# Loading the next table words between the two products of a plane

**Trace summary.** One profiled execution on the slowest core, in us unless ns is written; L12 is line 12 of the kernel. 1 busy time (PEld: TensorE's weight loads), 2 busy tenths in 40 slices (PEclk: granted clock), 3 DMA queues, 4 the chain that ended last, 5 costly groups with the idle time before them and its releaser, 6 DMA issues. The chain is left out here.

```text
span 15338.1 us, 310230 instructions
## 1 busy us (share of the span) xinstructions
PE 11036.3 (72%) x66977; PEld 8456.3 (55%) x66978; DVE 12219.0 (80%) x7176; ACT 5998.9 (39%) x9083; POOL 8365.9 (55%) x3107
## 2 busy tenths in 40 slices
PE   5887656764677777777777777777777777777764
PEld 2444334543565666666656665665666566566553
DVE  5554368887889888888988888898888888888873
ACT  1222123332444444444444444444444444444430
POOL 0000066551667666666766676676566666666740
PEclk9988855555899899999999999999999999999987
DMA  3334366553011100100110010111001100100129
GB/s 108 95 121 126 116 153 167 165 161 106 18 40 32 31 30 29 32 29 31 44 32 29 29 32 29 32 34 43 29 31 32 31 30 29 32 30 29 39 51 261
DMA packets 782562, 964.91 MB, mean 63 GB/s; under 512 B 264781, under 2 KB 709086, under 8 KB 773726
## 3 DMA queue, kind: packets, MB, share of 16 engines
q1 hardware_dynamic: 647658, 796.60, 18.1%
q10 hardware_dynamic: 134772, 166.98, 3.6%
HBM read 545.49 MB, written 417.93 MB: 63 GB/s over the span
## 5 line engine op out<-in xcount | busy, mean ns | idle before, releaser
L1304 POOL TENSOR_TENSOR c_part<-c_hx,c_hy x1536 | 4700.4, 3066 | 2896.8 <-DVE c_vol L1339 2896.8
L1417 PE MATMUL c_acc<-c_ident,c_prod_a 128*128 128x128 f32 x25725 | 3626.7, 297 | 2475.0 <-DVE c_prod_a L1358 2462.7
L1417 PEld LDWEIGHTS c_acc<-c_ident,c_prod_a 128*128 128x128 f32 x25725 | 3116.7, 153 | 3219.4 <-DVE c_prod_a L1358 3198.2
L1358 DVE TENSOR_TENSOR c_prod_a<-c_coef,c_patch 128x1920 f32 (+3 forms) x2052 | 3744.5, 1825 | 732.4 <-PE c_acc L1417 330.8
L1339 DVE TENSOR_TENSOR c_vol<-c_vol,c_part x1536 | 3032.0, 1974 | 757.6 <-issue 587.4
L1117 ACT ACTIVATE c_coef<-c_vol x2052 | 1253.0, 611 | 5318.7 <-DVE c_prod_b L1358 4822.8
L1358 DVE TENSOR_TENSOR c_prod_b<-c_coef,c_patch 128x1536 f32 (+3 forms) x2052 | 3172.3, 1546 | 1.2 <-PE c_acc L1417 0.7
L1417 PE MATMUL c_acc<-c_ident,c_prod_b 128*128 128x128 f32 x21540 | 2977.0, 290 | 72.8 <-DVE c_prod_b L1358 40.1
L1417 PEld LDWEIGHTS c_acc<-c_ident,c_prod_b 128*128 128x128 f32 x21540 | 2612.1, 151 | 229.0 <-DVE c_prod_b L1358 193.9
L1452 PE MATMUL c_acc<-c_zero_x,c_zero_w 128*128 128x384 bf16 x10260 | 2115.4, 339 | 174.7 <-issue 171.9
L1267 POOL TENSOR_TENSOR c_hx<-c_hx,c_om x576 | 1751.3, 3068 | 31.7 <-issue 18.1
(11 more groups left out here) (188 smaller groups left out, 6901.6 us busy)
## 6 DMA issues: line engine op xcount, KB each, us to landing
c_patch<-v_d SPq DMA_DIRECT2D x432, 424.0 KB, 3.9
om_d<-b_omst SPq DMA_DIRECT2D x144, 864.0 KB, 5.6
c_om<-om_d ACTq DMA_DIRECT2D x192, 648.0 KB
b_raw<-x_d SPq DMA_DIRECT2D x576, 192.0 KB, 3.9
v_d<-a_zero SPq DMA_DIRECT2D x36, 2448.0 KB, 20.8
v_d<-a_zero SPq DMA_DIRECT2D x32, 1296.0 KB, 20.9
a_xh<-in_x SPq DMA_DIRECT2D x64, 576.0 KB
x_d<-a_tmp SPq DMA_DIRECT2D x64, 576.0 KB, 7.4
```

Of the source, the lines that this page charges most:

```text
L1304: nc.gpsimd.tensor_tensor(dst, *hats_of(src, wy, wx), ALU.mult).then_inc(part_ready, 1)
L1358: nc.vector.tensor_tensor(out[:, 0:n * CCOL].rearrange("p (s x c) -> p s x c", s=n, c=GC), cf.rearrange("p (s x) -> p s x", x=BLK).unsquee ...
L1417: last = nc.tensor.matmul(acc[:, at + j * P:at + (j + 1) * P], prod[:, s * CCOL + j * P:s * CCOL + (j + 1) * P], ident[:], is_transpose=Tr ...
```

**Old kernel.**

| | before |
|---|---|
| median of 3 runs | 15324.5 us |
| profiled execution, its own time | 15340.33 us |
| its span | 15338.1 us |
| VectorE busy | 12219.0 us (80%), 7176 instructions |
| TensorE busy | 11036.3 us (72%) |
| GpSimd busy | 8365.9 us (55%) |
| ScalarE busy | 5998.9 us (39%) |
| additions, line 1339 | 1536 of 1974 ns mean, 757.6 us idle ahead of them |
| first products, line 1358 | 2052 of 1825 ns mean, 732.4 us idle ahead of them |
| second products, line 1358 | 2052 of 1546 ns mean, 1.2 us idle ahead of them |

**Reference program.**

```python
def _bilinear(v, px, py, H, W, b_idx, g_idx):
    x0, y0 = jnp.floor(px), jnp.floor(py)
    ...
    for dy, wy in ((0, 1.0 - wy1), (1, wy1)):
        for dx, wx in ((0, 1.0 - wx1), (1, wx1)):
            ...
            g = v[b_idx, yc, xc, g_idx]
            out = out + g * (wy * wx * valid)[..., None]
    return out
...
for ky in range(3):
    for kx in range(3):
        px = base_x + (kx - 1 + off[..., k, 0])
        py = base_y + (ky - 1 + off[..., k, 1])
        samp = _bilinear(value, px, py, H, W, b_idx, g_idx)
        out = out + samp * mask[..., k][..., None]
        k += 1
out = out.reshape(B, H, W, C) @ Wo
x = x + out.transpose(0, 3, 1, 2)
```

**Change tried.** The product no longer loads its own word. VectorE's sequencer loads the word of the next plane (`plane_next`) after the first product of a plane is issued and ahead of the wait for the second; within the eight interleaved rounds the word of the next tap follows in the same place. The product starts with a register move from `plane_next`. At the head of a step the first plane's word is loaded where the plane index is set, and the first tap's word ahead of the eight rounds. The words of a step are now 24 apart in the ring, where they were 21, and GpSimd clears the ring once at the start.

```diff
-WORD_RING = 8
+WORD_RING, WORD_ROW = 8, 24
...
             def add():
 
                 done = now(dve, a_reg)
-                word = fetch(dve, tap_word, now(dve, tap_at, WORD_RING * NWORD - 1), TAPMAX)
+                word = now(dve, tap_word, TAPMAX)
...
+            def next_tap():
+
+                dve.reg_load(tap_word, words[:, bass.ds(now(dve, tap_at, WORD_RING * WORD_ROW - 1), 1)])
+
+            def next_plane():
+
+                dve.reg_load(plane_next, words[:, bass.ds(now(dve, plane_at, WORD_RING * WORD_ROW - 1), 1)])
+                dve.reg_add(plane_at, plane_at, 1)
+
+            def product(ahead=False):
 
                 q = now(dve, q_reg)
-                word = fetch(dve, plane_word, now(dve, plane_at, WORD_RING * NWORD - 1), PLANEMAX)
+                dve.reg_mov(plane_word, plane_next)
+                word = now(dve, plane_word, PLANEMAX)
...
                     piece(prod_a, 0, (n + 1) // 2, a_ready)
+                    next_plane()
+                    if ahead:
+                        next_tap()
                     dve.wait_ge(b_free, q)
                     piece(prod_b, (n + 1) // 2, n // 2, b_ready)
 
                 split(dve, s_n, MINS, SHIFTS, pieces)
-                for r, n in ((q_reg, 1), (plane_at, 1), (row_reg, 1), (patch_at, PROW), (left, -1)):
+                for r, n in ((q_reg, 1), (row_reg, 1), (patch_at, PROW), (left, -1)):
                     dve.reg_add(r, r, n)
...
                         hold(dve, first_ready, now(dve, k_reg))
+                        next_tap()
                         with dve.Fori(0, ADDS) as x:
                             add()
                             with dve.If(now(dve, left, NTV) > 0):
-                                product()
+                                product(True)
+                            with dve.Else():
+                                next_tap()
+                                dve.sem_inc(spare, 1)
...
-                        dve.reg_mov(plane_at, now(dve, words_at, (WORD_RING - 1) * NWORD) + WORD_T)
+                        dve.reg_mov(plane_at, now(dve, words_at, (WORD_RING - 1) * WORD_ROW) + WORD_T)
+                        next_plane()
```

More of the change, by code:

```diff
@@ L986, in stage_c @@
         par = room.sb("par", [1, BG * NPAR], I32)
-        words = room.sb("words", [1, WORD_RING * NWORD], I32)
+        words = room.sb("words", [1, WORD_RING * WORD_ROW], I32)
         bias = room.sb("bias", [P, 2, 2 * TAPS])
@@ L1098, in _ @@
             hold(act, tables_in, 48)
-            hold(act, cleared, 4)
+            hold(act, cleared, 5)
             h_reg, c_reg, q_reg = counter(act, "act_step"), counter(act, "act_chunk"), counter(act, "act_plane")
@@ L1108, in load_om @@
                               om_d[:, bass.ds(c, 1)].rearrange("q a p k x -> p (a q) (k x)")).then_inc(om_in, 16)
-                act.dma_start(words[:, bass.ds((c & (WORD_RING - 1)) * NWORD, NWORD)], word_d[bass.ds(c, 1)]).then_inc(om_in, 16)
+                act.dma_start(words[:, bass.ds((c & (WORD_RING - 1)) * WORD_ROW, NWORD)], word_d[bass.ds(c, 1)]).then_inc(om_in, 16)
                 act.dma_start(bias[:, bass.ds(c & 1, 1)].rearrange("p a n -> p (a n)"),
@@ L1235, in _ @@
             nc.gpsimd.memset(vol[:], 0.0).then_inc(cleared, 1)
+            nc.gpsimd.memset(words[:], 0).then_inc(cleared, 1)
             pool.sem_inc(part_ready, PARTS_AHEAD)
@@ L1274, in _ @@
                         hold(pool, masked, k * K2 + (K2 + 1))
-                        pool.reg_mov(tap_at, (c & (WORD_RING - 1)) * NWORD)
+                        pool.reg_mov(tap_at, (c & (WORD_RING - 1)) * WORD_ROW)
                         def hats_of(src, wy, wx):
@@ L1279, in hats_of @@
                                     hy[:, bass.ds(src, wy * BLK)].rearrange("p (s x) -> p s x", x=BLK).unsqueeze(2).to_broadcast([P, wy, wx, BLK]))
-                        word = fetch(pool, word_reg, now(pool, tap_at, WORD_RING * NWORD - 1), TAPMAX)
+                        word = fetch(pool, word_reg, now(pool, tap_at, WORD_RING * WORD_ROW - 1), TAPMAX)
                         def place(shape):
@@ L1315, in _ @@
             dve.sem_inc(tap_done, TAPS_AHEAD)
-            dve.wait_ge(cleared, 4)
+            dve.wait_ge(cleared, 5)
             hold(dve, tables_in, 48)
@@ L1322, in _ @@
             tap_at, tap_word, plane_word = (counter(dve, f"dve_{n}") for n in ("tap_at", "tap_word", "plane_word"))
+            plane_next = counter(dve, "dve_plane_next")
             base_reg, words_at = counter(dve, "vol_base"), counter(dve, "dve_words")
@@ L1343, in add @@
                 dve.reg_add(tap_at, tap_at, 1)
-            def product():
+            def next_tap():
[4 more added lines that the diff above has]
+            def product(ahead=False):
                 q = now(dve, q_reg)
-                word = fetch(dve, plane_word, now(dve, plane_at, WORD_RING * NWORD - 1), PLANEMAX)
+                dve.reg_mov(plane_word, plane_next)
+                word = now(dve, plane_word, PLANEMAX)
                 s_lo, s_n = dve.snap(word >> 4), dve.snap(word & 15)
@@ L1384, in _ @@
                         dve.reg_mov(base_reg, ((now(dve, k_reg) + 1) & 1) * VOL)
-                        dve.reg_mov(tap_at, now(dve, words_at, (WORD_RING - 1) * NWORD) + 1)
+                        dve.reg_mov(tap_at, now(dve, words_at, (WORD_RING - 1) * WORD_ROW) + 1)
                         hold(dve, first_ready, now(dve, k_reg))
+                        next_tap()
                         with dve.Fori(0, ADDS) as x:
@@ L1400, in _ @@
                         dve.reg_mov(fresh, nx + ny - 2)
-                    dve.reg_mov(words_at, ((bg * NBLK + i * 2 + half + 1) & (WORD_RING - 1)) * NWORD)
+                    dve.reg_mov(words_at, ((bg * NBLK + i * 2 + half + 1) & (WORD_RING - 1)) * WORD_ROW)
             with dve.Fori(0, now(dve, left, NTV)) as t:
@@ L1408, in _ @@
             pe.sem_inc(b_free, 1)
-            pe.wait_ge(cleared, 4)
+            pe.wait_ge(cleared, 5)
             hold(pe, tables_in, 48)
@@ L1439, in _ @@
                         with pe.Fori(0, ny * nx) as e:
-                            pe.reg_mov(plane_at, (c & (WORD_RING - 1)) * NWORD + WORD_T)
+                            pe.reg_mov(plane_at, (c & (WORD_RING - 1)) * WORD_ROW + WORD_T)
                             with pe.Fori(0, nt) as t:
                                 q = now(pe, q_reg)
-                                word = fetch(pe, word_reg, now(pe, plane_at, WORD_RING * NWORD - 1), PLANEMAX)
+                                word = fetch(pe, word_reg, now(pe, plane_at, WORD_RING * WORD_ROW - 1), PLANEMAX)
                                 def pieces(n):
```

**Effect.** Change in run time: +1.4%.

The changed kernel takes 15549.2 us, median of 4 runs (15543.82 to 15558.83), where the kernel before took 15331.69 us beside it: the ratio is 1.0138, 95% interval [1.0126, 1.015], some 217 us slower. The profiled execution has a span of 15556.9 us. First, four lines of its page: the busy time of VectorE, the queue that carries instructions, and the groups of the additions and the first products. The columns are those of the page.

A forecast was written before the change was run, and what follows sets the result against it. VectorE was taken to set the pace, its sequencer at the small windows opening a step. Terms of -85, +95, +55 and some -35 us gave +30 us: 15355 us, with 15200 to 15450 us holding it 8 times in 10.

The forecast's parts named there:

- the sequencer stands still for a load wherever it is placed: Small windows opening a step: a load blocks the sequencer anywhere, so moving it leaves the 4.25 us cycle as it is.
- The rival of the forecast: Sequencer-paced cycles: load doesn't block, up to 0.64 us leave each; about 15150 us; chance of faster by over 0.2%: 0.30.
- the added move and register add lengthen the paced round by 0.1 us: Sequencer-paced cycle, addition to addition: the added move and second register add lengthen it by an estimated 0.1 us.
- the first product is issued earlier: After its addition: -85 us where VectorE takes over the pace; products late for other reasons give back some 35 us.
- the longer round: Sequencer-paced cycles: three times 0.1 us a step, +55 us.
- The gap of 0.44 us ahead of the fourth product: Where the cycle passes from the sequencer's pace to VectorE's, once a step: should go, -85 us over 192 steps.
- the head pays 0.5 us a step: Head of each step: first plane's load, 0.32 us, with address and register add about 0.5 us; +95 us over 192 steps.
- a word loaded sooner doesn't help in the tail: Tail, products without an addition: the first product waits for TensorE to empty its buffer, so an earlier word gains nothing.

**Why the prediction missed.**

The measured time, 15549.2 us against 15331.7 us before, is 194 us above the forecast of 15355 us and 99 us above the upper end of the range. The side was right (slower was the likeliest of the three), the size was not.

The main cause was in no term of my sum. The change writes its loads into every one of the seven forms of the product, in the rounds (the eight additions of a step, each with a product) and in the tail (the products that are left), and VectorE's group loop grows from 259 to 308 instructions. On the jump back to the start of the group loop, 31 times, the sequencer then stands still for 4.3 us (133 us in all) while instructions are fetched: the instruction queue moved 257 packets instead of 101. Three runs show that the length does it. The kernel before with 46 instructions that never run took 15506.59 us, ratio 1.0117, with the same 257 packets. The changed kernel with the tail's loads undone, 289 instructions, still had 257 packets and 15540.27 us; cut to 275 instructions with the same rounds it had 102 packets and took 15353.31 us, ratio 1.0012. Between these two, 187 us apart, the heads (from the last product of a step to the next addition) at boundaries between groups lost 154 us, 140 us of it standstills, and the other heads, whose code the cut made simpler, 43 us; the rounds took 5 us more. That 15353 us is near my forecast is luck: this kernel has cheaper heads than the one I forecast.

Point by point:

- That the sequencer stands still for a load wherever it is placed, and that moving it leaves the round as it is: this held. In the trace after, the register instruction behind a load begins when the load of about 0.31 us has ended (a load at 8162.029 us took 0.303, and the next record is at 8162.366), in the new place as in the old. With the tap's load moved alone the round that the sequencer paces took 4.45 us instead of 4.25, most of the growth being the jump of the next point, and the kernel 1.0016 of before. The rival of the forecast, a load that runs beside the issue of the second product and a time of 15150 us, is refuted by this. Its price also did not follow from its loads: two of them less in three rounds a step would be 369 us. The round read took 4.25 us for 3.97 us of work, so that at most 0.28 us a round, some 160 us in three rounds of 192 steps, could go, and that is near what the 15150 us has.
- That the added move and register add lengthen the paced round by 0.1 us: too little. 4.25 became 4.55 us in the rounds compared. I had left out the jump over the new branch for rounds without a product, some 0.17 us by the records between the product's last register instruction and the loop's (0.13 us apart before, 0.30 after), and the address work in front of the loads.
- That the first product is issued earlier, -85 us at the fourth product of a step and -35 us elsewhere, less 55 us for the longer round, a net of -65 us: the rounds as a whole came out at -48 us, 8318.5 to 8270.3 us, and that this is near is luck. In 190 steps the idle time ahead of first products in the rounds fell by 122 us (250 to 128 us), about the 120 us of the sum, but not in the place named. The gap of 0.44 us ahead of the fourth product, which should go, is 0.48 us in the step read in the trace after, and is now ended by ScalarE's copy; on average over the steps it went from 0.16 to 0.17 us.

```profile
8175.94 2.16 DVE L1370 TENSOR_TENSOR c_prod_a<-c_coef,c_patch 128x1920 f32 x1 [0.48 <-ACT c_coef L1117]
```

- The longer round, priced at 55 us in that sum, cost three times as much: the idle time ahead of the additions within the rounds grew by 163 us (102 to 265 us). What made up for it was in no term: the additions of the rounds took 96 us less (2989 to 2894 us). Additions overlapped GpSimd's work for 1306 us before and 1204 us after; those wholly beside it took 2.7 us on average in both traces, those beside none of it 1.5 us. As the windows of the two kinds differ too, this speaks for the overlap as the reason and does not show it.
- That the head pays 0.5 us a step, +95 us: of this size, but low. One step that I had read went from 3.06 to 3.60 us; the 159 heads away from boundaries grew by 0.68 us on average, 108 us. With the load added to the head of the kernel before alone, heads grew by 0.44 us and the kernel took 15405.16 us, ratio 1.0048. The other 0.24 us of a head were not taken apart.
- That a word loaded sooner doesn't help in the tail, which waits for TensorE: it held. Tails went from 2026.5 to 2040.2 us, and with the tail's loads put back the kernel changed by 9 us.

So the sum of the terms I had, with their measured sizes, is -48 for the rounds, 14 for the tails, 108 for the heads, and 14 for the heads at boundaries without the 126 us that the standstills add: about 88 us, or 15420 us, inside the range given. The step that failed is that I priced what the change executes and not what it makes the code weigh. The view of DMA queues by kind, read around a group boundary, would have shown that nothing was fetched there before; that 49 more instructions might change this was the question to ask of the diff.

**What to carry to other kernels.**

Count the instructions of a hardware loop before and after an edit, above all where code is repeated in each form of a branch, and read the packets of the instruction queue in the page: here 156 packets more, about five for each of 31 passes, were the loop being fetched again. Where the sequencer paced the work, moving a register load inside the loop gained nothing, since it took its 0.3 us in either place: with one load moved the round went from 4.25 to 4.45 us. The head between two steps was sequencer time that nothing covered, and a load put there was paid at every step: 0.44 us, 75 us in all. And a part that comes out near its forecast is worth splitting: the -48 us of the rounds were 122 us less of one wait, 163 us more of another and 96 us of shorter additions.

**What the runs showed of the hardware.**

VectorE's group loop brought 101 or 102 packets on the instruction queue with 225, 259, 260, 275 and 276 instructions, and 257 with 289 and 308: five packets of 8 KB for each of 31 passes, and 4.0 to 4.5 us of standstill a pass on average (one of about 2.8 us at the jump itself, where it is 0.24 us otherwise, and one of 0.4 to 2.4 us a dozen records later). The border therefore lies between 276 and 289 for a loop that begins where this one does. By the Trainium skill, "Runtime: NRT & Kernel Launch", section "Instruction fetch mechanics", the sequencer holds a window of two pages of 256 instructions. If that holds here, the place where a loop begins counts beside its length; no run here shows that dependence.

A register load from SBUF took about 0.31 us at the median on VectorE's sequencer, and never less than 0.297 us in any trace. These are the records of the two loads of the changed kernel, the tap's and the plane's:

```profile
L1349 DVEq TENSOR_LOAD <-c_words x1728: 297/305/580, 3817.3 to 15050.9; - x192
```

```profile
L1353 DVEq TENSOR_LOAD <-c_words x2244: 299/314/600, 3855.2 to 15103.9; - x187
```

In the kernel before, where one line did both, the median was 317 ns. The same page and section of the Trainium skill give about 200 ns a register for this instruction; the records of this kernel show half as much again, and they decide.
